# Moving 256 of 2048 tokens of the convolution taps to GpSimd in a two-layer eight-core kernel

**Profile.** The page is one execution under the profiler, slowest core; times in us unless marked ns, Lnnn a source line. Parts: engine busy times, 40 slices in busy tenths (PEclk is TensorE's granted clock), DMA queues, the critical chain, the costliest instruction groups (busy, mean ns, idle before and its releaser), DMA issues.

```text
span 2279.9 us, 55710 instructions; the slowest of 8 cores (2240.5 to 2279.9 us)
## 1 busy us (share of the span) xinstructions
PE 1950.5 (86%) x21064; PEld 1129.4 (50%) x21064; DVE 1429.4 (63%) x1978; ACT 1171.8 (51%) x1731; POOL 512.2 (22%) x508
## 2 busy tenths in 40 slices
PE   5899967777777777664899999979999999999998
PEld 4444325545554554533566666644444444444443
DVE  3699885657666666623677777655655565556553
ACT  5688967567765766522444445414333333333331
POOL 0012004343333433312554555510000000000000
PEclk8899979789888888876999999999999999999999
DMA  6798637565656655599899998793113111221121
GB/s 179 181 221 178 135 104 206 153 176 160 190 145 164 185 143 169 133 241 255 261 259 267 262 270 261 240 273 105 47 47 83 57 47 47 79 61 47 38 47 47
DMA packets 285155, 351.23 MB, mean 154 GB/s; under 512 B 205872, under 2 KB 207280, under 8 KB 277728
## 3 DMA queue, kind: packets, MB, share of 16 engines
q1 hardware_dynamic: 251840, 218.49, 34.6%
q0 software_dynamic: 33056, 129.17, 21.5%
HBM read 265.02 MB, written 86.32 MB: 154 GB/s over the span
## 4 chain that ended last, share of the span: by engine, by line
PE 47%; DVE 22%; issue 14%; ACT 10%; DMA 3%; SPq 3%; POOL 1%; DVEq 1%; ACTq 0%; POOLq 0%
PE banks L2204 13%; PE banks L2217 10%; DVE cv_sb L575 7%; PE banks L1036 6%; PE banks L1624 3%; PE banks L1006 2%; SPq L1567 2%; DVE vo_sb L1797 2%; PE banks L1002 1%; PE banks L1105 1%; PE banks L2142 1%; ACT osq_sb L1722 1%; DMA xt_sb<-xtok 1%; ACT pre_sb L475 1%; PE banks L1053 1%
## 5 line engine op out<-in xcount | busy, mean ns | idle before, releaser
L2293 ACT ACTIVATE g_sb<-banks,xs_sb 128x512 bf16<-128x512 f32 x128 | 87.9, 687 | 328.0 <-PE banks L2204 307.1
L2204 PE MATMUL banks<-tg_sb,xqT_sb 128*128 128x512 fp8e4 x1024 | 242.1, 379 | 0.0
L2204 PE MATMUL banks<-tu_sb,xqT_sb 128*128 128x512 fp8e4 x1024 | 241.9, 379 | 0.0
L575 DVE SCALAR_TENSOR_TENSOR cv_sb<-pre_sb,convs_sb,cv_sb 128x2048 f32<-128x2048 f32 x96 | 226.5, 2359 | 19.6 <-ACT cv_sb L487 10.3
L2217 PE MATMUL banks<-td_sb,hT_sb 128*128 128x512 fp8e4 x1024 | 225.7, 379 | 0.0
L2413 DVE SCALAR_TENSOR_TENSOR h_sb<-banks,xs_sb,g_sb 128x512 bf16<-128x512 f32 x128 | 95.9, 750 | 133.1 <-ACT g_sb L2293 70.3
L1036 PE MATMUL banks<-gw_sb,xnb_sb 128*128 128x512 bf16 x512 | 154.7, 463 | 18.5 <-issue 9.1
L2204 PEld LDWEIGHTS banks<-tu_sb,xqT_sb 128*128 128x128 bf16 x1024 | 100.2, 98 | 120.8
L2217 PEld LDWEIGHTS banks<-td_sb,hT_sb 128*128 128x128 bf16 x1024 | 99.6, 98 | 117.5
L2204 PEld LDWEIGHTS banks<-tg_sb,xqT_sb 128*128 128x128 bf16 x1024 | 98.4, 98 | 114.0 <-issue 0.4
L1514 POOL TENSOR_SCALAR wr_sb<-wr_sb,thr_sb 128x1024 f32<-128x1024 f32 x96 | 119.7, 1248 | 87.1 <-DMA wr_sb<-wg 37.3
(11 more groups left out here) (283 smaller groups left out, 3958.4 us busy)
## 6 DMA issues: line engine op xcount, KB each, us to landing
wf_sb<-wg SPq DMA_DIRECT2D x16, 1024.0 KB, 7.6
wf_sb<-wu SPq DMA_DIRECT2D x16, 1024.0 KB, 6.6
wf_sb<-wd SPq DMA_DIRECT2D x16, 1024.0 KB, 5.9
wr_sb<-wg POOLq DMA_DIRECT2D x32, 512.0 KB, 9.0
wr_sb<-wu POOLq DMA_DIRECT2D x32, 512.0 KB, 8.9
wr_sb<-wd POOLq DMA_DIRECT2D x32, 512.0 KB, 6.7
xt_sb<-xtok SPq DMA_DIRECT2D x16, 512.0 KB, 4.4
xt_sb<-ffw POOLq DMA_DIRECT2D x16, 512.0 KB, 5.4
```

Source lines behind the costliest of these rows:

```text
L575: V.scalar_tensor_tensor(cv, pre[:, i:i + T], convs_t[:, jj * 4 + i:jj * 4 + i + 1], cv, OP.mult, OP.add).then_inc(*ve.done("cv", jj))
L2204: mm = T_.matmul(pb[bank], xqT_t[c % 2][:, k * 128:(k + 1) * 128], wt, start=(k == 0), stop=(k == NCH - 1))
L2293: S.activation(g_t[n % 2], pb[n % 2], AF.Silu, scale=xs_t[s % 2][:, 3:4]).then_inc(*ac.done("gs", s, n))
```

**Old kernel.**

- median of 3 runs: 2285.3 us (2272.93 to 2287.28)
- profiled execution, its own time: 2281.48 us
- span of the slowest core in the profile: 2279.9 us
- spans of the eight cores: 2240.5 to 2279.9 us
- busy over the whole span: PE 86%, PEld 50%, DVE 63%, ACT 51%, POOL 22%
- 0 to 100 us: PE 70.0, DVE 45.6, ACT 56.6, POOL 4.1 us busy, clock 0.85
- 100 to 200 us: PE 100.0 (465 matmuls), DVE 95.4, ACT 86.1, POOL 13.3 us busy, clock 1.00
- 200 to 300 us: PE 91.5, DVE 90.3, ACT 89.3, POOL 14.1 us busy, clock 0.98

**Reference program.**

```python
x = hidden_states * rsqrt(mean(hidden_states**2, -1) + EPS) * norm_w      # (T=2048, 1024)
def _causal_conv_silu(x, w):
    xp = jnp.pad(x, ((0, 0), (K - 1, 0), (0, 0)))                          # K = 4
    y = sum((xp[:, i:i + T, :] * w[:, i] for i in range(K)))
    return jax.nn.silu(y)
q = _causal_conv_silu(x @ q_w.T, conv_q_w)     # 1024 channels
k = _causal_conv_silu(x @ k_w.T, conv_k_w)     # 1024 channels
v = _causal_conv_silu(x @ v_w.T, conv_v_w)     # 2048 channels
...
```

**Change tried.** The last 256 tokens of each block (`TV` = 1792 and beyond) leave ScalarE's first tap and VectorE's three; GpSimd does all four taps for them, in seven operations (`conv_tail`: four tensor_scalar multiplications, three tensor_tensor additions), with the norm weights' tile `nw_t` as its scratch. SiLU and the next evacuation into the buffer wait for both engines. GpSimd paces its weight loads by its own tails instead of TensorE's blocks. In the token phase VectorE makes all flat copies, and the 14 small loads are issued one behind each chunk from chunk 5 on instead of all behind chunk 5.

```diff
--- before.py
+++ after.py
@@ -286,6 +286,8 @@
     st_fq = [sig(f"ffw_stored{i}", 16) for i in range(2)]
     st_fsc = sig("fsc_stored", 16)
     FA, FQ = 4, 15
+    PO = sig("pa_pool")
+    TV = 1792
 
     def hs(hh, w=64):
         return slice(hh * w, (hh + 1) * w)
@@ -300,6 +302,13 @@
 
     def pa_sync(Y):
         ve, ac = VE["pa"], AC["pa"]
+        smalls = [(convs_t, d_conv), (lowtri, d_c["c_lowtri"]), (blk32, d_c["c_blk32"]), (ident32, d_c["c_ident32"]),
+                  (ones32, d_c["c_ones32"])]
+        for r in (0, 1):
+            smalls += [(dtb_t[hs(r), :], d_dtb[:, hs(r, 8)].partition_broadcast(64)),
+                       (expA_t[hs(r), :], d_alog[:, hs(r, 8)].partition_broadcast(64))]
+        smalls += [(onw_t, d_onw), (id2, d_c["c_id2"]), (cmean, d_c["c_cmean"]), (ramp, d_c["c_ramp"]),
+                   (strict, d_c["c_strict"])]
         for out, in_ in [(bias_t, d_c["c_biases"]), (idb, d_c["c_ident_bf"])]:
             Y.dma_start(out=out, in_=in_).then_inc(*consts.done())
         for c in range(NT):
@@ -308,16 +317,10 @@
             Y.dma_start(out=xt_t[c % 3], in_=xtok[c * CC:(c + 1) * CC, :]).then_inc(*ldx[c % 3].done(c))
             if c == 0:
                 Y.dma_start(out=nw_t, in_=d_nw.partition_broadcast(128)).then_inc(*nwl.done())
-            if c == 5:
-                for r in (0, 1):
-                    Y.dma_start(out=dtb_t[hs(r), :], in_=d_dtb[:, hs(r, 8)].partition_broadcast(64)).then_inc(*small.done())
-                    Y.dma_start(out=expA_t[hs(r), :], in_=d_alog[:, hs(r, 8)].partition_broadcast(64)).then_inc(*small.done())
-                for out, in_ in [(convs_t, d_conv), (onw_t, d_onw), (ident32, d_c["c_ident32"]),
-                                 (ones32, d_c["c_ones32"]), (lowtri, d_c["c_lowtri"]),
-                                 (blk32, d_c["c_blk32"]), (id2, d_c["c_id2"]),
-                                 (cmean, d_c["c_cmean"]), (ramp, d_c["c_ramp"]),
-                                 (strict, d_c["c_strict"])]:
-                    Y.dma_start(out=out, in_=in_).then_inc(*small.done())
+            for out, in_ in smalls[c - 5:c - 4] if c >= 5 else ():
+                Y.dma_start(out=out, in_=in_).then_inc(*small.done())
+        for out, in_ in smalls[NT - 5:]:
+            Y.dma_start(out=out, in_=in_).then_inc(*small.done())
         for c in range(NT):
             Y.wait_ge(*xnf_done(c))
             Y.dma_start(out=s_xn[:, c, :, :], in_=xnf_t[:, c * 1024:(c + 1) * 1024]).then_inc(*stxn.done(c))
@@ -361,8 +364,30 @@
         paced = [("k", d_kw, o) for o in range(0, 8192, 2048)] + [("v", d_vw, o) for o in range(0, 16384, 2048)] + [
             ("g", d_gw, o) for o in range(0, 16384, 2048)]
         n = 0
+        def conv_tail(jj):
+
+            pre, cv = pre_t[jj % 2], cv_t[jj % 2]
+            G.wait_ge(*ac("ev", jj, 1))
+            if jj >= 2:
+                G.wait_ge(*ac("si", jj - 2))
+            elif jj == 0:
+                G.wait_ge(*small.end())
+                G.wait_ge(*ve("xk", NT - 1))
+            G.tensor_scalar(cv[:, TV:T], pre[:, TV:T], convs_t[:, jj * 4:jj * 4 + 1], None, OP.mult).then_inc(*PO.done())
+            for i in range(1, 4):
+                tap = nw_t[:, (i - 1) * (T - TV):i * (T - TV)]
+                G.tensor_scalar(tap, pre[:, i + TV:i + T], convs_t[:, jj * 4 + i:jj * 4 + i + 1], None,
+                                OP.mult).then_inc(*PO.done())
+                G.wait_ge(*PO.last())
+                G.tensor_tensor(cv[:, TV:T], cv[:, TV:T], tap, OP.add).then_inc(*PO.done("cv", jj))
+
+        def store_ternary(i):
+            G.wait_ge(*ac("fq", i))
+            G.dma_start(out=s_fq[i * 128:(i + 1) * 128, :], in_=xs_t0[i % 2]).then_inc(*st_fq[i % 2].done(i))
+
+        conv_tail(0)
         for jj in range(1, 24):
-            G.wait_ge(*PE["pa"]("pj", jj, 1))
+            conv_tail(jj)
             if jj <= len(paced):
                 piece(*paced[jj - 1], 2048)
             if jj == 3:
@@ -383,15 +408,18 @@
                 for b in range(4):
                     G.dma_start(out=ga_t[32 * b:32 * b + 6, :], in_=d_c["c_ga"]).then_inc(*signs.done())
                     G.dma_start(out=gb_t[32 * b + 6:32 * b + 30, :], in_=d_c["c_gb"]).then_inc(*signs.done())
-        for i in range(5, 8):
-            G.wait_ge(*ac("fq", i))
-            G.dma_start(out=s_fq[i * 128:(i + 1) * 128, :], in_=xs_t0[i % 2]).then_inc(*st_fq[i % 2].done(i))
+            if jj >= 22:
+                store_ternary(jj - 17)
+        for jj in range(24, 32):
+            conv_tail(jj)
+            if jj == 24:
+                store_ternary(7)
         G.wait_ge(*ve("finv"))
         G.dma_start(out=s_fsc.rearrange("a i p -> p (a i)"), in_=fs_t[:, 8:16], allow_slow_non_contiguous=True).then_inc(*st_fsc.done())
 
     def xnf_done(c):
 
-        return (VE if c % 2 else AC)["pa"]("xnf", c)
+        return VE["pa"]("xnf", c)
 
     def pa_tensor(T_):
         pe, ve, ac = PE["pa"], VE["pa"], AC["pa"]
@@ -471,6 +499,7 @@
             S.wait_ge(*pe("pj", jj, h))
             if jj >= 2:
                 S.wait_ge(*ve("cv", jj - 2))
+                S.wait_ge(*PO("cv", jj - 2))
             b0 = 4 * (jj % 2) + 2 * h
             S.activation(pre_t[jj % 2][:, 3 + h * 1024:3 + h * 1024 + 1024], banks[:, b0 * 512:b0 * 512 + 1024],
                          AF.Copy).then_inc(*ac.done("ev", jj, h))
@@ -484,18 +513,15 @@
                 S.wait_ge(*ac("si", jj - 2))
             else:
                 S.wait_ge(*ve("halo"))
-            S.activation(cv_t[jj % 2], pre_t[jj % 2][:, 0:T], AF.Copy,
+            S.activation(cv_t[jj % 2][:, 0:TV], pre_t[jj % 2][:, 0:TV], AF.Copy,
                          scale=convs_t[:, jj * 4:jj * 4 + 1]).then_inc(*ac.done("tap", jj))
 
         def silu(jj):
             S.wait_ge(*ve("cv", jj))
+            S.wait_ge(*PO("cv", jj))
             if jj >= 3:
                 S.wait_ge(*stq[jj % 3](jj - 3))
             S.activation(post_t[jj % 3], cv_t[jj % 2], AF.Silu).then_inc(*ac.done("si", jj))
-
-        def flat(c):
-            S.wait_ge(*pe("XT", c))
-            S.activation(xnf_t[:, c * 1024:(c + 1) * 1024], pbb[4 + c % 2], AF.Copy).then_inc(*ac.done("xnf", c))
 
         for c in range(NT):
             S.wait_ge(*ldx[c % 3](c))
@@ -509,8 +535,6 @@
             S.wait_ge(*ac.last())
             S.activation(rms_t[:, NT + c:NT + c + 1], rms_t[:, NT + c:NT + c + 1], AF.Exp,
                          scale=-0.5).then_inc(*ac.done("rms", c))
-            if c % 2:
-                flat(c - 1)
             if c == 12:
                 evac_half(0, 0)
         S.wait_ge(*small.end())
@@ -572,8 +596,8 @@
             V.wait_ge(*ac("tap", jj))
             for i in range(1, 4):
                 V.wait_ge(*ve.last())
-                V.scalar_tensor_tensor(cv, pre[:, i:i + T], convs_t[:, jj * 4 + i:jj * 4 + i + 1], cv, OP.mult,
-                                       OP.add).then_inc(*ve.done("cv", jj))
+                V.scalar_tensor_tensor(cv[:, 0:TV], pre[:, i:i + TV], convs_t[:, jj * 4 + i:jj * 4 + i + 1],
+                                       cv[:, 0:TV], OP.mult, OP.add).then_inc(*ve.done("cv", jj))
 
         for c in range(NT):
             V.wait_ge(*ac("rms", c))
@@ -583,7 +607,7 @@
                 V.wait_ge(*nwl.end())
             V.scalar_tensor_tensor(xk_t[c % 2], xt_t[c % 3], rms_t[:, NT + c:NT + c + 1], nw_t, OP.mult,
                                    OP.mult).then_inc(*ve.done("xk", c))
-            if c % 2 == 0 and c:
+            if c:
                 flat(c - 1)
         flat(NT - 1)
         V.wait_ge(*small.end())
```

**Outcome.** Slower: a run takes 4.6% more time than it did.

The changed kernel takes 2384.38 us (median of 4 runs) against 2286.29 us before in the same comparison: ratio 1.0465, 95% interval 1.0432 to 1.0497, 4.65% slower. The profiled execution has a span of 2383.2 us on its slowest core (cores 2351.1 to 2383.2).

What follows compares the result with a forecast made beforehand. VectorE's taps were taken to bound the steady projections; serialized with GpSimd they would take 9.7 us a block. 2285 + 59 - 6, taken a little lower for partial overlap, gave 2335 us, range 2298 to 2370.

Steps and rivals of the forecast that it cites:

- GpSimd's own time: Projections: seven quarter-width GpSimd operations, 3 x 0.6 + 4 x 0.33 = 3.1 us a block, estimated from 128x1024 operations.
- the waiting: Projections: if every GpSimd operation holds up a VectorE tap, the two engines work one after the other.
- What bounds the stage before: Steady projections: VectorE's taps set 7.37 us a block, TensorE needs about 6.9, ScalarE sets 8.0 in eight middle blocks.
- taps that no one hinders: Strongest way to a faster kernel: GpSimd slips in beside taps, 11 + 6 us saved, 2268 us; over 1% faster: 0.07.
- That GpSimd's operations and the taps exclude each other: Projections: nearly the whole overlap is lost, read from one L575 tap of 3.09 us against a median of 2.35.
- The sum 9.7 us a block: Projections: 3 x 2.19 of VectorE plus 3.1 of GpSimd, against 7.8 before; 59 us more over 31 blocks.
- The token phase: Before the projections: spread small loads and no 1.02 us copies on ScalarE should give back 6 us.
- The transposes: Token phase: the rest of its time is bound by the loads and by transposes at 1.2 GHz.

**Why the prediction was wrong.**

The prediction forecast a slower kernel, 2335 us with a range of 2298 to 2370; measured were 2384.38 us. The direction, the place and the kind of cause held; the size was half of the loss. Two steps failed. GpSimd's own time was put at 3.1 us a block and was 6.2 us and up to 1.1 us of DMA issues; and the waiting was charged to VectorE, while GpSimd does nearly all of it, 3.6 us a block against at most 0.4.

**The main cause.** In the projections each block of 32 matmuls needs three f32 convolution taps of VectorE, each with two inputs in SBUF, and now also seven short GpSimd operations that read SBUF. A GpSimd operation that comes while a tap runs is held until the tap ends: 0.72 and 0.91 us become up to 2.5 and 2.7 us, and one operation gets through per tap. Seven operations against three taps, on top of a tail that takes 6.2 us even unhindered, make GpSimd the bottleneck, busy 28.7 of 30 us; ScalarE's SiLU waits 121.7 us in all for it, and VectorE stands idle for 119.3 us until ScalarE has made a block's first tap. A block takes 11.15 us instead of 7.85, 102 us over 31 blocks. Two runs show it: with seven memsets of about the same time in place of the operations, which read nothing, no GpSimd operation was stretched (0.955 us median, 0.962 at most) and the kernel took 2272.3 us in its profiled execution; with only one of VectorE's three taps per block left, GpSimd's part untouched, it took 2306 us instead of 2384 (one run).

**What bounds the stage before: right.** It was put down to VectorE's taps, 7.37 us a block, with TensorE's 6.9 us close behind and ScalarE's 8.0 in eight blocks. With GpSimd's tail cut to three operations (its last two taps left out) the kernel took 2264 us, 0.9919 of before. The prediction had given 2268 us for taps that no one hinders.

**That GpSimd's operations and the taps exclude each other: right, but who pays was wrong.** The prediction read it from one meeting, in which a 2.35 us GpSimd operation had started first and the tap behind it took 3.09 us instead of 2.35 (0.74 us lost of 0.94 us that the two had in common), and let VectorE pay for each in full. In the changed kernel the usual meeting is the other one: the tap is there first, for 2.1 us, and the short operation waits. All 86 operations of over 1.3 us end 0.58 to 0.60 us (additions) or 0.79 to 0.80 us (multiplications) after the end of a tap. Where such an operation then runs on into the next tap, that tap loses 0.28 us beside an addition and 0.03 us beside a multiplication. GpSimd's busy time in its 224 operations is 143.5 + 115.3 + 43.4 = 302 us where 186 us is the sum of the minima (912 x 96 + 721 x 96 + 915 x 32 ns): GpSimd pays 116 us, VectorE 0.13 x 96 = 12.6 us at most (mean tap 2.214 us, minimum 2.083). With three GpSimd operations a block VectorE lost only 0.3 us to 2.5 us of them.

The Trainium skill ("SBUF — State Buffer", "SBUF: two separate sides") says that whichever of the two starts first gets the shared ports for its whole instruction, and the other is blocked. The trace agrees where the tap was first. It does not where a GpSimd multiplication was: 39 taps started while one still had 0.69 us to run, and lost 0.03 us each.

**GpSimd's own time: mis-sized by half.** The prediction scaled 128x1024 operations by the width, 0.33 us for a tensor_scalar of 256 columns and 0.6 for a tensor_tensor, 3.1 us a block. Unhindered they take 0.91 and 0.72, with 0.15 us between a multiplication and the addition that waits for it, 6.2 us a block, and in most blocks DMA issues take up to 1.1 us more. So even without any contention GpSimd stood at up to 7.3 us a block, beside VectorE's former 7.4: the change had no margin. The 128x1024 tensor_scalar that the estimate was scaled from (a multiplication and an addition in place, in a later stage) took 1.12 us; that a plain multiplication of a quarter of the columns takes 0.91 is measured, and its cause stays open.

**The sum 9.7 us a block: low.** VectorE's 6.6 and GpSimd's 3.1 added up to less than the 11.15 measured. With the true 6.2 + 1.1 a plain sum would be 13.9, too much, as the operations of a hindered tail get through beside the taps, one for each. What the trace shows is a pair of blocks: a free tail of 6.2 us with VectorE idle, a hindered tail of 13.4 us beside six taps, and 1.1 us of DMA issues behind each, 21.9 us for two. Over the 32 blocks GpSimd's operations are held 116 us, 3.6 us a block, on top of 7.3.

**The token phase: right.** 6 us of gain were forecast. The start of the steady blocks came 5.6 us earlier, and with this part alone the kernel took 2271 us against 2283, ratio 0.9958 (0.994 to 0.9975). In the profiled execution of that kernel the steady blocks start 3.3 us earlier. The transposes were said to run at 1.2 GHz; the granted clock before was 0.83 from 20 to 40 us and 0.74 from 40 to 60 us, so they did for a part of the time only.

**The price per token.** With 128 tokens on GpSimd instead of 256 the kernel took 2354.7 us, against 2287.2 before (one run each): about two thirds of the loss for half the tokens. In a hindered tail the held operations were still 2.0 to 2.6 us long, since a tap's length sets that and not their own.

Not tried: tails issued only while VectorE has no tap to run, and VectorE taps with only one input in SBUF. That the second input matters is therefore not shown by a run here.

**What to carry to other kernels.**

Before a slice of VectorE's elementwise work goes to GpSimd, count operations, not elements: where both read SBUF and VectorE's instruction has two SBUF inputs, here one GpSimd operation got through per VectorE instruction, so a block with three long taps had room for three short operations and not for seven. Ask for both orders of meeting when you read a contention from a trace, as a short operation behind a long one loses up to the whole length of the long one. And take the duration of a small operation from an operation of the same form and width: scaled down by width from another one, the multiplication was put at a third of what it took here.

**What was not expected of the hardware.**

GpSimd's f32 multiplication by a per-partition scalar took 0.91 us at 128x256 and 0.59 at 128x128 at the least, 2.5 ns a column between the two, and its f32 addition 0.72 and 0.45, 2.1 ns a column; its memset of 128x1024 f32 took 0.955 us, of 128x768 0.737. The memsets ran at full speed beside VectorE's taps, and the taps beside them (median 2.084, minimum 2.083 us). A GpSimd operation that was running when a tap started did not hold it up for its whole rest: of a multiplication at 128x256 the last 0.66 us or so cost the tap nothing, of an addition the last 0.20 us; the cause stays open. TensorE's granted clock fell to between 0.79 and 0.87 in every 30 us window from 120 to 330 us of the changed kernel, where it waits for evacuations (busy 19 to 24 of 30 us), against 1.00 from 90 to 180 us before. GpSimd's operations make up 69% of the chain of waits from 110 to 427 us, so the clock looks like a consequence of the waiting and not its cause; no run tests it.
